# First layer's keys and values as three fp32r products, context split on GpSimd, queries ahead of keys

**Trace summary.** How to read it: one execution, slowest core, us unless ns; L and a number is a source line. 1 busy time by engine, 2 the same in 40 slices (tenths; PEclk the granted TensorE clock), 3 DMA queues, 4 the chain that set the end, 5 groups by cost and what they waited for, 6 DMA issues and landing times.

```text
span 1828.3 us, 32546 instructions
## 1 busy us (share of the span) xinstructions
PE 1708.0 (93%) x11840; PEld 1224.9 (67%) x11840; DVE 1206.6 (66%) x2792; ACT 1060.2 (58%) x2333; POOL 142.2 (8%) x207
## 2 busy tenths in 40 slices
PE   3879999999999988999999989999999799999999
PEld 2324343444434333788888878888887689999998
DVE  5666776767676552488888888888888653333332
ACT  2345666766666575587778877877777531111111
POOL 2110101101000000001000000000000100000000
PEclk8779999999999898999999999999999999999999
DMA  6322223222222222566656767666667330000000
GB/s 162 115 85 65 94 83 99 73 94 84 87 72 61 87 62 75 141 164 173 182 151 183 192 175 206 181 174 179 168 168 177 114 127 24 24 24 24 24 24 12
DMA packets 169479, 201.62 MB, mean 110 GB/s; under 512 B 25956, under 2 KB 117220, under 8 KB 169320
## 3 DMA queue, kind: packets, MB, share of 16 engines
q1 hardware_dynamic: 169032, 199.14, 38.9%
q10 hardware_dynamic: 288, 0.39, 0.2%
HBM read 131.84 MB, written 67.63 MB: 109 GB/s over the span
## 4 chain that ended last, share of the span: by engine, by line
PE 79%; DVE 10%; ACT 6%; issue 3%; DVEq 1%; DMA 1%; ACTq 0%; POOL 0%; SPq 0%
PE c_d L2121 10%; PE c_sums L2136 10%; PE b_d L1379 8%; PE b_d L1391 8%; PE a_d L499 6%; PE a_escore L472 5%; PE b_d L1458 5%; PE a_d L569 3%; PE a_d L577 3%; PE a_mscore L484 3%; PE a_d L553 3%; PE b_score L1446 3%; PE b_d L1475 2%; DVE a_mx L802 2%; DVE b_t L1781 2%
## 5 line engine op out<-in xcount | busy, mean ns | idle before, releaser
L802 DVE TENSOR_REDUCE a_mx<-a_mscore 128x2 f32<-128x1024 f32 x247 | 302.3, 1224 | 173.0 <-PE a_mscore L484 171.6
L639 ACT ACTIVATE a_pt<-a_escore 128x1024 f32<-128x1024 f32 x256 | 262.5, 1025 | 165.6 <-PE a_escore L472 165.4
L1605 ACT ACTIVATE b_pr<-b_t,b_nmax 128x256 f32<-128x256 f32 x512 | 254.4, 501 | 121.3 <-DVE b_nmax L1781 120.7
L2220 ACT ACTIVATE c_gT<-c_d,c_b 128x256 f32<-128x256 f32 x128 | 53.7, 472 | 267.7 <-PE c_d L2121 267.7
L1781 DVE CUSTOM_DVE_ANT_0 b_t<-b_t,b_minus 128x256 f32<-128x256 f32 x512 | 191.1, 429 | 16.9
L1777 DVE TENSOR_TENSOR b_t<-b_score,b_mask 128x1024 f32<-128x1024 f32 x128 | 154.9, 1210 | 65.2 <-PE b_score L1446 65.2
L472 PEld LDWEIGHTS a_escore<-a_qst,a_kst 50*128 50x128 f32 x512 | 50.0, 191 | 180.9 <-ACT a_pt L639 109.6
L472 PE MATMUL a_escore<-a_qst,a_kst 50*128 50x512 f32 x512 | 133.7, 518 | 24.7 <-ACT a_pt L639 23.5
L2265 DVE CAST c_g_high<-c_gT 128x512 fp32r<-128x512 f32 x64 | 40.2, 629 | 172.4 <-ACT c_gT L2220 172.4
L2121 PE MATMUL c_d<-c_ln_high,c_w_high 128*128 128x256 f32 x512 | 145.4, 284 | 2.4 <-DVE c_ln_low L2267 2.4
L2121 PE MATMUL c_d<-c_ln_high,c_w_low 128*128 128x256 f32 x512 | 145.6, 284 | 0.0
(11 more groups left out here) (166 smaller groups left out, 3248.6 us busy)
## 6 DMA issues: line engine op xcount, KB each, us to landing
b_qst<-b_q SPq DMA_DIRECT2D x96, 256.0 KB, 4.7
b_kst<-b_k SPq DMA_DIRECT2D x96, 256.0 KB, 6.4
b_q<-b_qparts SPq DMA_DIRECT2D x64, 256.0 KB, 4.2
b_k<-b_kparts SPq DMA_DIRECT2D x64, 256.0 KB, 3.6
a_qst<-a_q_parts SPq DMA_DIRECT2D x192, 64.0 KB, 2.2
a_kst<-a_k_parts SPq DMA_DIRECT2D x186, 64.0 KB, 2.2
a_k_parts<-a_kparts SPq DMA_DIRECT2D x32, 256.0 KB, 2.3
a_q_parts<-a_qparts SPq DMA_DIRECT2D x32, 256.0 KB, 2.3
```

Of the source, the lines that this page charges most:

```text
L639: nc.scalar.activation(pt[:, at % RING, :, :], escore[:], ACT.Exp, scale=SCALE).then_inc(exp_done.sem, 1)
L802: nc.vector.tensor_reduce(mx[:, 2 * pair:2 * pair + 2, q], maxima_bank(b, n)[:], AX_X, ALU.max).then_inc(max_done.sem, 1)
L1605: last = nc.scalar.activation(pr[:, u % 2, j, :], t[:, u % 2, j, :], ACT.Exp, scale=-1.0, bias=nmax[:, u, j:j + 1], accum_out=esum[:, u, j ...
```

**Starting point.**

- median of 3 runs: 1830.99 us (1829.23 to 1831.66)
- the profiled execution: 1830.12 us, span 1828.3 us, mean granted clock 0.965
- busy over the span: PE 1708.0 us (93%), DVE 1206.6 (66%), ACT 1060.2 (58%), POOL 142.2 (8%)
- 175 to 260 us (first layer, about 1.1 bodies): PE 83.42 of 85.00 us, DVE 60.28, ACT 55.72, POOL 8.32; PEclk 1.00
- 0 to 30 us / 30 to 60 us: PE 12.73 / 15.21 us busy, PEclk 1.00 / 0.64

**Reference program.**

```python
q = layer_norm(transpose(zt_prev + pos_enc), ln_q_g, ln_q_b)
kv = layer_norm(transpose(za + pos_enc), ln_kv_g, ln_kv_b)
Q = split(q @ Wq)
K = split(kv @ Wk)
V = split(kv @ Wv)
attn = einsum('bhqd,bhkd->bhqk', Q, K) / sqrt(DH)
ctx = einsum('bhqk,bhkd->bhqd', softmax(attn), V)
r = ctx @ Wo + q
out = gelu(layer_norm(r) @ W1 + b1) @ W2 + b2 + r
```

**Patch.** Wk and Wv are loaded into the ring of the exponentials (`pt`), which is not in use yet, and split once: ScalarE writes the high part (fp32r), VectorE the low part. The normalised context is written by ScalarE in place into its token tile (after all of its transposes), and split for every batch: for batch 0 by ScalarE and VectorE, for the others by GpSimd with a copy of 128x1024 and a subtraction of 128x1024. Each matmul of keys and values becomes three fp32r matmuls into the same bank: high by high, high by low, low by high. In positions 14 and 15 the queries now go ahead of the keys, and with them the signals' order (`nth`), the stores to scratch, and the high and low parts. Position 9 keeps its order.

```diff
-        wq, wk, wv = (sb(n, [P, CT, C]) for n in ("wq", "wk", "wv"))
+        wq = sb("wq", [P, CT, C])
+        wk, wv = (sb(n, [P, 2, CT, C], F32R) for n in ("wk", "wv"))
...
-        kvnT = [sb(f"kvnT{s}", [P, CT, T]) for s in range(2)]
+        kvp = [sb(f"kvp{s}", [P, 2, CT, T], F32R) for s in range(2)]
...
+        kvn = tokn[1][:].rearrange("p (c t) n -> p c (t n)", c=CT)
+        PRODUCTS = ((0, 0), (0, 1), (1, 0))
...
-            14: ["E0", "M0", ("k", 2, 0, 0), "E1", "M1", ("k", 2, 0, 1)],
-            15: ["E0", "M0", ("q", 2, 0, 0), "E1", "M1", ("q", 2, 0, 1)],
+            14: ["E0", "M0", ("q", 2, 0, 0), "E1", "M1", ("q", 2, 0, 1)],
+            15: ["E0", "M0", ("k", 2, 0, 0), "E1", "M1", ("k", 2, 0, 1)],
...
+        def nth(s, m):
+
+            return 1 + (s if m == 0 else 1 - s)
...
             def body(i):
-                put(i + 1, 0, 0)
+                put(i + 1, 1, 0)
...
-                put(i + 2, 1, 0)
+                put(i + 2, 0, 0)
...
+            def split_context(b):
+                if not there(b) or b == 0:
+                    return
+                v_filled.need(pool, b - 2, 2)
+                chan_done[1].need(pool, b, CT)
+                nc.gpsimd.tensor_copy(kvp[b % 2][:, 0], kvn).then_inc(kvn_high.sem, 1)
+                kvn_high.need(pool, b, 1)
+                nc.gpsimd.tensor_tensor(kvp[b % 2][:, 1], kvn, kvp[b % 2][:, 0].bitcast(F32), ALU.subtract).then_inc(kvn_low.sem, 1)
+
...
                 rsqrt(i + 2, 1)
+                split_context(i + 2)
                 add_positions(i + 3)
...
+                if s == 0:
+                    pe_.wait_ge(chan_done[0].sem, chan_done[0].at(b, k + 1))
+                    mm = nc.tensor.matmul(at, wq[:, k, m * P:(m + 1) * P], qnT[b % 3][:, k, :], start=first_k, stop=last_k)
+                else:
+                    kvn_low.need(pe_, b, 1)
+                    for n, (x, y) in enumerate(PRODUCTS):
+                        mm = nc.tensor.matmul(at, wk[:, x, k, m * P:(m + 1) * P], kvp[b % 2][:, y, k, :],
+                                              start=(first_k and n == 0), stop=(last_k and n == 2))
...
-                    mm = nc.tensor.matmul(at[:, t * C:(t + 1) * C], kvnT[b % 2][:, k, token:token + P], wv[:, k, :],
-                                          start=(k == 0), stop=(k == CT - 1))
+                    for n, (x, y) in enumerate(PRODUCTS):
+                        mm = nc.tensor.matmul(at[:, t * C:(t + 1) * C], kvp[b % 2][:, x, k, token:token + P], wv[:, y, k, :],
+                                              start=(k == 0 and n == 0), stop=(k == CT - 1 and n == 2))
...
                 elif s == 1:
-                    dst = kvnT[b % 2]
-                    v_filled.need(act, b - 2, 2)
+                    dst = kvn
+                    chan_filled[1].need(act, b, CT)
...
+            def first_context_high():
+                chan_done[1].need(act, 0, CT)
+                nc.scalar.activation(kvp[0][:, 0], kvn, ACT.Copy).then_inc(kvn_high.sem, 1)
+
+            def high_weights():
+                act.wait_ge(qkv_in.sem, 16 * QKV)
+                for n, w in enumerate((wk, wv)):
+                    nc.scalar.activation(w[:, 0], raw_weight(n), ACT.Copy).then_inc(w_high.sem, 1)
...
+            def first_context_low():
+                kvn_high.need(dve, 0, 1)
+                nc.vector.tensor_tensor(kvp[0][:, 1], kvn, kvp[0][:, 0].bitcast(F32), ALU.subtract).then_inc(kvn_low.sem, 1)
+
+            def low_weights():
+                for n, w in enumerate((wk, wv)):
+                    w_high.need(dve, 0, n + 1)
+                    nc.vector.tensor_tensor(w[:, 1], raw_weight(n), w[:, 0].bitcast(F32), ALU.subtract).then_inc(w_low.sem, 1)
```

More of the change, by code:

```diff
@@ L166, in first_layer, with raw_weight @@
         tokn = [sb(f"tokn{s}", [P, TT, C]) for s in range(2)] + [tokr]
-        kvnT = [sb(f"kvnT{s}", [P, CT, T]) for s in range(2)]
+        kvp = [sb(f"kvp{s}", [P, 2, CT, T], F32R) for s in range(2)]
         parts = [sb(n + "parts", [P, 2, CT, T], F32R) for n in "qk"]
+        kvn = tokn[1][:].rearrange("p (c t) n -> p c (t n)", c=CT)
+        PRODUCTS = ((0, 0), (0, 1), (1, 0))
+        def raw_weight(n):
+            return pt[:, n].rearrange("p e t -> p (e t)")[:, 0:CT * C].rearrange("p (k n) -> p k n", k=CT)
         pos_in = sig("pos_in", 1, 16)
@@ L174, in first_layer @@
         late_in = sig("late_in", 1, 16)
+        w_high = sig("w_high", 2)
+        w_low = sig("w_low", 2)
+        kvn_high = sig("kvn_high", 1)
+        kvn_low = sig("kvn_low", 1)
         consts = sig("consts", 1)
@@ L269, in first_layer @@
         read |= {("chan", s, c): (chan_done[s], c + 1) for s in range(3) for c in range(CT)}
-        read |= {(n, m): (low[m], "kq".index(n) + 1) for n in "qk" for m in range(CT)}
+        read |= {(n, m): (low[m], nth("qk".index(n), m)) for n in "qk" for m in range(CT)}
         read |= {("v", u): (v_done, u + 1) for u in range(2)}
@@ L346, in _ @@
                 load(consts_in, shifts[:, i, :], rowwise(W[n + "_b"], CT), True)
-            for dst, n in ((wq, "Wq"), (wk, "Wk"), (wv, "Wv")):
-                load(qkv_in, dst[:], matrix(W[n]))
+            for dst, n in ((wq[:], "Wq"), (raw_weight(0), "Wk"), (raw_weight(1), "Wv")):
+                load(qkv_in, dst, matrix(W[n]))
             for dst, n in ((wo, "Wo"), (w1, "W1"), (w2, "W2")):
@@ L363, in put @@
                     return
-                low[m].need(sp, b, 2 - s)
+                low[m].need(sp, b, nth(s, m))
                 for part in range(2):
@@ L549, in project @@
             def project(b, s, m, k):
-                w, src = ((wq, qnT[b % 3]), (wk, kvnT[b % 2]))[s]
-                pe_.wait_ge(chan_done[s].sem, chan_done[s].at(b, k + 1))
                 at = claim(pe_, "qk"[s], b, m) if k == 0 else bank("qk"[s], b, m)
-                mm = nc.tensor.matmul(at, w[:, k, m * P:(m + 1) * P], src[:, k, :], start=(k == 0), stop=(k == CT - 1))
-                if k == CT - 1:
+                first_k, last_k = k == 0, k == CT - 1
+                if s == 0:
[6 more added lines that the diff above has]
+                                              start=(first_k and n == 0), stop=(last_k and n == 2))
+                if last_k:
                     mm.then_inc(qk_filled[m].sem, 1)
@@ L609, in position @@
                     elif name in "qk":
-                        if b == 0 and numbers == (0, 0) and name == "k":
-                            pe_.wait_ge(qkv_in.sem, 16 * QKV)
+                        if b == 0 and numbers == (0, 0):
+                            if name == "q":
+                                pe_.wait_ge(qkv_in.sem, 16 * QKV)
+                            else:
+                                w_low.need(pe_, 0, 2)
                         project(b, "qk".index(name), *numbers)
@@ L637, in exponentials @@
                     pv_done.need(act, before, pair // NP * TT + k + 1)
+                if b == 0 and n == 0:
+                    w_low.need(act, 0, 2)
                 act.wait_ge(exp_filled.sem, exp_filled.at(b, n + 1))
@@ L668, in keep_tokens @@
                     return
-                chan_filled[s].need(act, b - 1, CT)
+                if s == 1:
+                    kvn_low.need(act, b - 1, 1)
+                else:
+                    chan_filled[s].need(act, b - 1, CT)
                 for u in range(2):
@@ L697, in high_part @@
                 parts_out[m].need(act, b - 1, 4)
-                qk_filled[m].need(act, b, 2 - s)
+                qk_filled[m].need(act, b, nth(s, m))
                 nc.scalar.activation(parts[s][:, 0, m, :], bank("qk"[s], b, m), ACT.Copy).then_inc(high[m].sem, 1)
@@ L752, in position @@
                     negative_maxima(i + 1, 0)
+                    if i == FIRST:
+                        high_weights()
                 if p == 9:
@@ L756, in position @@
                     to_channels(i + 2, 1)
+                    if i == FIRST:
+                        first_context_high()
                 exponentials(*unit_of_exp(i, p, 1))
@@ L780, in position @@
                 if p == 14:
+                    high_part(i + 2, 0, 0)
+                if p == 15:
                     high_part(i + 2, 1, 0)
-                if p == 15:
-                    high_part(i + 2, 0, 0)
             for i in range(FIRST, HELD):
@@ L828, in low_part @@
                     return
-                high[m].need(dve, b, 2 - s)
+                high[m].need(dve, b, nth(s, m))
                 nc.vector.tensor_tensor(parts[s][:, 1, m, :], bank("qk"[s], b, m), parts[s][:, 0, m, :].bitcast(F32),
                                         ALU.subtract).then_inc(low[m].sem, 1)
+            def first_context_low():
[5 more added lines that the diff above has]
+                    nc.vector.tensor_tensor(w[:, 1], raw_weight(n), w[:, 0].bitcast(F32), ALU.subtract).then_inc(w_low.sem, 1)
             def low_maxima(b, g):
@@ L908, in position @@
```

(7 more changed lines are left out.)

**Forecast.** TensorE was taken as the limit in the steady first layer (83.42 of 85.00 us busy). Savings of 1.6 us a batch over seven batches, with the start cancelling out, gave -11 us: likeliest 1820 us, range 1811 to 1828.

**After the run.** New time over old: 0.9978, so close to no change.

The changed kernel takes 1826.27 us in the median of 7 runs (1822.85 to 1829.61), against 1830.99 us before (1828.61 to 1831.66). The ratio is 0.9978, with a 95% interval from 0.9968 to 0.9989. It is 4.7 us faster between the medians, 2 to 6 us by the interval. The forecast was 11 us, with 1828 us as the upper end of its range and 1811 us as the lower one.

What follows compares the result with a forecast made beforehand.

Steps and rivals of the forecast that it cites:

- 1.6 us in each body: Steady first layer: shorter matmuls of values and keys save 1.6 us a batch, 11 us over seven full batches.
- the values: First layer's values: fp32r products in place of float32 matmuls save 0.96 us a batch, all on the path.
- the 0.48 us: Values in the first layer: each float32 matmul takes 0.48 us, from four taking 1.92 us start to start.
- The pair in position 9: Two of a batch's four key matmuls lie back to back in position 9: 0.54 us saved.
- Position 15: The other two key matmuls move here, where TensorE already waited for the row maximum: 0.1 us saved.
- The split on GpSimd: Copy and subtraction, started at 225.85 us, end near 230.6, before position 15's keys at 231.61: 1 us left.
- The rival by which it would be late in every body: GpSimd's copy or subtraction takes 1.5 times as long; TensorE waits 2 to 3 us at position 15; 1837 us; slower 0.07.
- The start: Extra copy, weights' split and subtraction delay first keys 1 us; batch 0's second key half gives about 1 back.

**Why the gain was less than half of the forecast.**

The forecast was 11 us less, 1.6 us in each body; the time fell by 4.7 us, and a steady body (one batch's turn in the first layer) by 0.7 us, from 80.06 to 79.36. A stretch is what TensorE does between two scores; a product is one of the three fp32r matmuls that replace a float32 matmul.

**The main cause: a fixed part of every stretch was counted as a part of the float32 matmul.** The prediction took the time from the first value matmul to the next score, 1.92 us for four, as 0.48 us each, but for the products it took the bare distance of two starts in the middle of a long row of them, 0.12 us. The two are not the same measure. With the float32 matmuls of the values issued twice, eight took 3.65 us where four took 1.93; with the products issued twice, 24 took 3.06 us where 12 took 1.62. So a float32 matmul of 256 columns costs 0.43 us, three products 0.36 us, and about 0.2 us of each stretch is paid in either form. The term that was mis-sized is the 0.48 us: the values gave 0.61 us a body, where 0.96 was forecast. The keys, of 512 columns, show the same part: three products take 0.90 us to the next score and one takes 0.43 us, 0.235 us each and 0.2 us fixed. One float32 matmul of 512 columns took 1.05 us to the next score; without the 0.2 us that is an estimated 0.85 us, where the prediction had 0.96. The pair in position 9 gave 0.31 us, where 0.54 was forecast. Values and keys together are 0.58 of the 0.88 us a body that were missing (1.6 forecast, 0.72 found).

Of a float32 matmul the Trainium skill says, on its page "FP8 and Floating Point Precision", section "TensorE Precision Notes", that true FP32 takes four passes through the array. The runs come near it: the 0.43 us of a float32 matmul are 3.6 times the 0.120 us of a product, so three products save 0.07 us, a sixth of the float32 matmul and not a quarter.

**A wait that the prediction left out.** The change writes the normalised context over its own source, so ScalarE has to wait until both halves of the transposes are done, and the exponential behind it comes later. The half position in which this happens, in position 13, grew from 2.25 to 2.45 us in each body. With a buffer of its own for the context it went back to 2.25 us and the body from 79.36 to 79.15 us. The diff shows this wait, and TensorE's next score hangs on that exponential; the prediction put no cost on it.

**Position 15.** The prediction had said that the shorter keys give little there, 0.1 us, since VectorE's maxima hold TensorE. They gave 0.16 us in the first half position and lost 0.16 us again in the first half of position 0: the direction was right, the sum is nothing. The scores for the row maximum are 1.82 us apart before the change, 1.83 us after it, and 1.82 us with one product in place of three. So the maxima hold the position and TensorE's time does not count there. (With one product the body grew to 81.99 us, since the granted clock fell behind the position.)

**The split on GpSimd.** It was forecast to fit, with 1 us to spare, and it did, with 2.2 us to spare (227.97 against 230.18 us in one body): 1.04 us for the copy (expected up to 2.4), 2.36 us for the subtraction. Cutting its work to 4 columns left the body at 79.36 us. The rival by which it would be late in every body, and the suspicion that its traffic slows the others, both fall. The rival was also mis-reckoned: from the prediction's own start, 225.85 us, a copy or a subtraction 1.5 times as long ends at 231.8 us and both at 233.0 us, so 0.2 to 1.4 us late for keys at 231.61 us, and not 2 to 3.

**The start.** An extra delay of 1 us was forecast, and 1 us back from the keys at the lowered clock. Up to the first scores the delay was 2.5 us (39.69 against 37.18 us), and the second of the two first projections started 2.5 us later too (25.61 against 23.12 us). VectorE's subtraction of the context took 3.37 us there, and 1.23 us with GpSimd's addition moved behind it, but compared at an equal clock this move brought the first scores only 0.3 us nearer. By 178 us the profiled run of the changed kernel led by 1.34 us. This lead is not shown to be the change's: the run with GpSimd's split cut, with the same work up to there but for one batch's split, came to this mark at 179.67 us, behind the 179.37 us of the kernel before. Its mean granted clock over the first 40 us was 0.78, the changed kernel's 0.93.

**The sum.** In the two profiled runs, 1.3 us from the start, 3.6 us from five steady bodies, 0.6 us from the next, and 0.9 us lost in the last one before 734 us make 4.6 us, against 4.7 us between the medians. Only the 3.6 us of the steady bodies are shown to be the change's. The two bodies behind them took 159.95 us before and 160.27 us after, but 158.10 us in the run with GpSimd's split cut and 158.15 us in the one with its addition moved, whose steady bodies were as long as the changed kernel's. In the first of these two bodies the mean granted clock was 0.92 before and 0.91 after, and 0.93 and 0.94 in those two runs; it took 80.24 us after and 78.76 and 78.77 us there. So most of these 2 us goes with a longer stretch at the lowered clock in the profiled run; what made it longer is not shown.

**What to carry to other kernels.**

Price both sides of a replacement in the same way: by the difference between a stretch with n and one with 2n instructions, not by a stretch's length over its count on one side and the distance of two starts on the other. The part of a stretch that doesn't shrink matters more the shorter the stretch is. When a change removes a buffer by writing in place, ask which wait for "the first half" turns into a wait for "all", and which engine stands behind it. When an engine waits for another in a position, look at the starts of what that other engine is fed: if they do not move, shorter work there only becomes waiting.

**What was not expected of the hardware.**

**Less work made the kernel slower.** Keys of one product in position 15 took TensorE from 4.58 to 4.18 busy us in 5 us, and behind it the granted clock went to 0.50, the lower of its two levels (1.2 of 2.4 GHz), in each steady body: 2.6 us more for 0.9 us of matmuls less. The changed kernel has waits in the same place and stayed at 1.00. The Trainium skill's page "TensorE: Matmul & The Clock Gate", in its section "HAM oscillation — how this bites in real kernels", tells of a kernel whose waits send the clock down anew in each turn of its loop. In this run too the clock went down anew in each turn, with waits for VectorE and ScalarE, 0.44 us the longest of them in position 15, in place of waits for a DMA.

**GpSimd beside VectorE.** A VectorE subtraction with both inputs in SBUF took 3.37 us (128x1024) and 2.83 us (128x512) while GpSimd added two tiles, and 1.23 and 0.67 us without it. The Trainium skill's page "SBUF — State Buffer", in its section "SBUF: two separate sides", says that these two engines share a pair of ports as an exclusive lock, and that a VectorE operation with two SBUF inputs takes part in it; the trace agrees: the addition beside the longer subtraction ended at 24.38 us, and the subtraction 1.09 us later, at 25.47 us, about its length alone. In the steady bodies VectorE's row maxima, which read PSUM, stayed at 1.22 to 1.23 us while GpSimd split the context.
